# Transformer blocks (FFN, attention, FFN) on eight cores: score banks that rotate with the FFN's, in runs of two and three steps

**Profile.** How to read it: one execution, slowest core, us unless ns; L and a number is a source line. 1 busy time by engine, 2 the same in 40 slices (tenths; PEclk the granted TensorE clock), 3 DMA queues, 4 the chain that set the end, 5 groups by cost and what they waited for, 6 DMA issues and landing times.

```text
span 2972.7 us, 65594 instructions; the slowest of 8 cores (2968.1 to 2972.7 us)
## 1 busy us (share of the span) xinstructions
PE 2926.4 (98%) x24594; PEld 1650.4 (56%) x24874; DVE 1058.9 (36%) x1863; ACT 1418.4 (48%) x1570; POOL 314.4 (11%) x559
## 2 busy tenths in 40 slices
PE   7999999999999999999999999999999999999999
PEld 5445866544464464554654446446455465444588
DVE  6333222454423424424345443342442434212111
ACT  2111000223777778778732377777877772111100
POOL 2010200100010010110110001101011011000011
PEclk9999999999999999999999999999999999999999
DMA  8986867775465364573677546436447366111142
GB/s 263 273 205 174 198 182 226 215 191 165 152 191 156 128 183 148 154 210 102 173 230 191 165 157 191 155 129 175 157 141 213 112 178 177 40 43 38 63 144 92
DMA packets 225378, 481.42 MB, mean 162 GB/s; under 512 B 92336, under 2 KB 141744, under 8 KB 215152
## 3 DMA queue, kind: packets, MB, share of 16 engines
q1 hardware_dynamic: 204736, 401.94, 46.5%
q0 software_dynamic: 20336, 75.25, 8.5%
HBM read 386.94 MB, written 83.89 MB: 158 GB/s over the span
## 4 chain that ended last, share of the span: by engine, by line
PE 95%; DMA 2%; issue 1%; DVE 1%; ACT 0%; SPq 0%; DVEq 0%; ACTq 0%; POOLq 0%
PE psF L603 22%; PE psS L603 21%; PE psF L643 11%; PE psV L643 10%; PE psV L1368 10%; PE psS L1351 9%; PE psS L1093 7%; PE psV L1111 2%; PE psS L1111 2%; DMA wint<-L_ffn_w_up 1%; DMA rb<-L_attn_x 0%; PE psV L1073 0%; DMA x1s<-rb 0%; PE psF L523 0%; DVE thb L697 0%
## 5 line engine op out<-in xcount | busy, mean ns | idle before, releaser
L1389 ACT ACTIVATE eb<-psS,cb 128x1024 bf16<-128x1024 f32 x1024 | 1085.2, 1110 | 344.6 <-PE psS L1351 344.5
L674 ACT ACTIVATE thb<-psS 128x512 f32<-128x512 f32 (+1 forms) x198 | 115.8, 585 | 651.6 <-PE psS L603 646.6
L1368 PEld LDWEIGHTS psV<-Vs,eb 128*128 128x128 bf16 x8192 | 281.3, 97 | 198.0 <-issue 187.8
L603 PE MATMUL psF<-xall,wus 128*128 128x512 bf16 x1454 | 371.5, 379 | 6.9 <-DVE hsb L705 2.4
L603 PE MATMUL psF<-xall,wgs 128*128 128x512 bf16 x1442 | 368.9, 379 | 5.2 <-issue 0.3
L603 PE MATMUL psS<-xall,wgs 128*128 128x512 bf16 (+1 forms) x1550 | 361.5, 373 | 7.3 <-DVE wgs L744 2.9
L643 PE MATMUL psF<-wds,hsb 128*128 128x256 bf16 x3072 | 368.6, 273 | 0.0
L603 PE MATMUL psS<-xall,wus 128*128 128x512 bf16 (+1 forms) x1556 | 362.5, 373 | 4.0 <-DVE hsb L705 2.2
L1368 PE MATMUL psV<-Vs,eb 128*128 128x65 bf16 x8192 | 336.9, 193 | 0.0
L643 PE MATMUL psV<-wds,hsb 128*128 128x256 bf16 x3048 | 333.6, 273 | 1.3 <-DVE rb L713 1.3
L643 PEld LDWEIGHTS psV<-wds,hsb 128*128 128x128 bf16 x3048 | 298.1, 98 | 36.9 <-issue 1.8
(11 more groups left out here) (89 smaller groups left out, 1752.4 us busy)
## 6 DMA issues: line engine op xcount, KB each, us to landing
wgs<-wgT SPq DMA_DIRECT2D x120, 512.0 KB, 4.4
wus<-wuT SPq DMA_DIRECT2D x120, 512.0 KB, 5.6
wds<-wdT SPq DMA_DIRECT2D x40, 1536.0 KB, 10.3
rb<-L_attn_x SPq DMA_DIRECT2D x64, 256.0 KB, 7.5
x1s<-rb POOLq DMA_DIRECT2D x64, 256.0 KB, 5.7
xb<-x1s SPq DMA_DIRECT2D x32, 512.0 KB, 7.3
wgs<-w SPq DMA_DIRECT2D x32, 512.0 KB, 5.2
wus<-w SPq DMA_DIRECT2D x32, 512.0 KB, 5.4
```

Source lines behind the costliest of these rows:

```text
L603: inst = e.matmul(out[:, 0:n], w[:, o:o + 128], xall[:, xo:xo + n], start=(dc == 0), stop=(dc == 7))
L674: e.activation(th, gate_bank(u, j)[:, 0:n], AF.Silu, scale=QS).then_inc(s_gc, 1)
L1368: inst = e.matmul(bank(psV, par)[:, qt * 65:(qt + 1) * 65], eb[:, (i % NE) * 1024 + par * 512 + qt * 128: (i % NE) * 1024 + par * 512 + (q ...
L1389: e.activation(eb[:, (i % NE) * 1024:(i % NE + 1) * 1024], psS[:, (i % 2) * 1024:(i % 2 + 1) * 1024], AF.Exp, bias=cb8[:, hp:hp + 1], scal ...
```

**Old kernel.**

| what | value |
| --- | --- |
| time, median of 3 runs | 2972.44 us (lowest 2969.53) |
| the profiled execution | 2974.29 us; span of its slowest core 2972.7 us |
| TensorE busy | 2926.4 us, 98% |
| ScalarE, VectorE busy | 1418.4 us (48%), 1058.9 us (36%) |
| TensorE on the chain that ended last | 95% |
| granted TensorE clock | 1.00 on all eight cores |
| attention of sequence 0, 710 to 1490 us | TensorE 774.06 us, ScalarE 592.55 us, VectorE 290.44 us, DMA share 0.53 |
| attention of sequence 1, 1720 to 2480 us | TensorE 753.85 us, ScalarE 575.94 us, VectorE 281.45 us, DMA share 0.55 |
| last unit, 2620 to 2900 us | TensorE 279.11 us, DMA share 0.23 |
| HBM read and written | 386.94 MB, 83.89 MB |

**Reference program.**

```python
def ffn(x, wg, wu, wd):              # weights are int32, dequantized by 1/127
    h = silu(x @ wg.T) * (x @ wu.T)  # 1024 -> 3072
    return h @ wd.T                  # 3072 -> 1024

x = x + 0.5 * ffn(layernorm(x), w_gate, w_up, w_down)      # x: 16 x 2048 x 1024, float32
# attention: xn = layernorm(x) * g + b; q, k, v = xn @ W + b; 16 heads of 64
# softmax(q k^T / 8) v, no mask
x = x + attention(layernorm(x))
x = x + 0.5 * ffn(layernorm(x), w_gate, w_up, w_down)      # the same weights again
```

**Patch.** There are now three pairs of banks (two of psS, and psF). They go around between scores and FFN: a run of attention has two or three steps; a run of three takes the pair that the FFN used, once the FFN's results are copied out of it, and the FFN goes on in the pair of the run's first step, once its exponential is taken, which for that step is done in two halves with semaphores of their own. In a run of three, all but the last held value step go ahead of the scores. 196 runs per sequence, 120 of them with three steps, in place of 256. The runs of three are put at ticks where a gate or a down block has just ended. Attention is spread over 2560 ticks of five FFN units (2200 of four before), for which the first 512-token unit of the second FFN of sequence 0 moves ahead of the projections of sequence 1. The second FFN of sequence 1 is two units of 512 tokens and one of 1024. The gate's copy and the residual come some ticks earlier in VectorE's order, the projections no longer wait for the last residual, and the last store waits are on the DMA queue's engine. The core of the diff:

```diff
--- before.py
+++ after.py
@@ -26,11 +26,9 @@
 
 KV = 66
 NE = 6
-LAG = 2
-HEAD = 80
-TAIL = 24
+HEAD = 88
+STEP_TICKS = 2560
 
 
 def after(e, sem, value):
@@ -143,9 +141,11 @@
     units = [Unit("F", 0, 0, 0, G=1536, from_int=True), Unit("F", 0, 3, 1536)]
     units += [Unit("Q", 0, g, 512 * g) for g in range(4)]
     units += [Unit("F", 1, g, 512 * g, shared=True, chain=(g == 0)) for g in range(4)]
+    units += [Unit("F", 0, 0, 0, ffn=1, shared=True)]
     units += [Unit("Q", 1, g, 512 * g) for g in range(4)]
-    units += [Unit("F", 0, g, 512 * g, ffn=1, shared=True, chain=(g == 0)) for g in range(4)]
-    units += [Unit("F", 1, 0, 0, G=2048, ffn=1)]
+    units += [Unit("F", 0, g, 512 * g, ffn=1, shared=True, chain=(g == 1)) for g in range(1, 4)]
+    units += [Unit("F", 1, g, 512 * g, ffn=1, shared=True) for g in range(2)]
+    units += [Unit("F", 1, 2, 1024, G=1024, ffn=1)]
     t = j = J = Q = R = 0
     for u in units:
         u.t0, u.j0, u.J0, u.Q0, u.R0 = t, j, J, Q, R
@@ -168,7 +168,7 @@
         return True
     if u.kind == "Q" and u.g == 1:
         return True
-    return u.G == 2048 and 4 <= l < 8
+    return u.G == 1024 and 4 <= l
 
 
 def pe_count(t):
@@ -228,13 +228,113 @@
 
 
 START = [before_unit(lambda u, s=s: u.chain and u.s == 1 - s) + HEAD for s in range(2)]
-FIRST = 8
-STEP_TICKS = 4 * UNITS[-2].n_ticks() - HEAD - TAIL
-def ticks_of(i):
-    spread = STEP_TICKS - FIRST
-    return spread * (i + 1) // 512 - spread * i // 512 + (FIRST if i == 0 else 0)
+def make_bursts(most):
+    clean = []
+    for g in range(5):
+        clean += [576 * g + 16 * i + 8 for i in range(24)]
+        clean += [576 * g + 384 + 24 * m for m in range(1, 9)]
+    at, i, bursts, runs = HEAD, 3, [(0, 3)], []
+    while i < 512:
+        left = 16 - i % 16
+        want = HEAD + STEP_TICKS * i // 512
+        near = min((c for c in clean if c >= at + 8), key=lambda c: abs(c - want), default=0)
+        if left % 2:
+            good = left == 3 or abs(near - want) <= 8
+        else:
+            good = left >= 6 and abs(near - want) <= 8 and most >= 2
+        if good:
+            to, steps, most = near, 3, most - 1
+        else:
+            to, steps = max(want, at + 6), 2
+        bursts.append((i, steps))
+        runs.append(to - at)
+        at = to
+        i += steps
+    runs.append(HEAD + STEP_TICKS - at)
+    return bursts, runs
+THREES = sum(steps == 3 for _, steps in make_bursts(512)[0])
+BURSTS, RUNS = make_bursts(THREES - THREES % 6 - 1)
+assert all(i // 16 == (i + steps - 1) // 16 for i, steps in BURSTS)
+class Banks:
+    def __init__(self):
+        self.step = {}
+        self.before = {}
+        self.gate = {}
+        self.up = {}
+        self.down = {}
+        self.early = {}
+        self.done = {}
+        for s in range(2):
+            self.fill(s)
+    def fill(self, s):
+        chain = next(u for u in UNITS if u.chain and u.s == 1 - s)
+        first = UNITS.index(chain)
+        ticks = [(u, *t) for u in UNITS[first:first + 5] for t in u.ticks()]
+        cur, need, last = 2, 0, {}
+        n = {"gate": 0, "up": 0, "down": 0}
+        fresh = False
+        def take(table, key, c):
+            nonlocal fresh
+            table[key] = (cur, need, fresh)
+            if fresh:
+                self.early[need - 1] = c
+            fresh = False
+        def run(lo, hi):
+            for u, what, i, k in ticks[lo:hi]:
+                if what == "gu":
+                    j = u.j0 + i
+                    if k == 0:
+                        take(self.gate, j, 0)
+                    if k == 8:
+                        take(self.up, j, 1)
+                    n["gate"] += k == 7
+                    n["up"] += k == 15
+                else:
+                    if k == 0:
+                        take(self.down, u.R0 + i, (u.R0 + i) % 2)
+                    n["down"] += k == 23
+        run(0, HEAD)
+        at = HEAD
+        for (i, steps), ticks_here in zip(BURSTS, RUNS):
+            for q in range(steps):
+                p = (cur + 1 + q) % 3
+                self.step[s, i + q] = p
+                self.before[s, i + q] = last.get(p)
+                last[p] = i + q
+            if steps == 3:
+                self.done[s, i + 2] = dict(n)
+                cur = (cur + 1) % 3
+                need = 512 * s + i + 1
+                fresh = True
+            run(at, at + ticks_here)
+            at += ticks_here
+        assert cur == 2
+        run(at, len(ticks))
+BANKS = Banks()
+HALVES = sorted(BANKS.early)
 
 
 def pairs(units):
...
@@ -550,14 +650,26 @@
 
 
 
+    def pair_bank(p, c):
+        return bank(psF, c) if p == 2 else bank(psS, 2 * p + c)
     def gate_bank(u, j):
-        return bank(psF, 0) if u.shared else bank(psS, 2 * (j % 2))
+        return pair_bank(BANKS.gate[j][0], 0) if u.shared else bank(psS, 2 * (j % 2))
 
     def up_bank(u, j):
-        return bank(psF, 1) if u.shared else bank(psS, 2 * (j % 2) + 1)
+        return pair_bank(BANKS.up[j][0], 1) if u.shared else bank(psS, 2 * (j % 2) + 1)
 
     def down_bank(u, R):
-        return bank(psF, R % 2) if u.shared else bank(psV, R % 2)
+        return pair_bank(BANKS.down[R][0], R % 2) if u.shared else bank(psV, R % 2)
+    def await_exponents(e, place):
+        pair, need, first = place
+        if first:
+            e.wait_ge(s_eh, HALVES.index(need - 1) + 1)
+        else:
+            after(e, s_exp, need)
 
     def ffn_pe(e, u, pv, nx):
         nb, h = 1 if u.shared else 2, hidden_of(u)
@@ -581,6 +693,8 @@
                         await_input(e, u, tok // 128, (tok + n) // 128)
                     if j >= nb:
                         e.wait_ge(s_gc, j - nb + 1)
+                    if u.shared:
+                        await_exponents(e, BANKS.gate[j])
                     if i == 0 and after_shared:
                         if u.shared:
                             e.wait_ge(s_do, u.R0 - 1)
...
@@ -632,6 +748,8 @@
                     if R >= 2:
                         e.wait_ge(s_do, R - 1)
                 a = k // 12
+                if u.shared and k == 0:
+                    await_exponents(e, BANKS.down[R])
                 last = nx is None and i == u.nd - 1
                 out = down_bank(u, R)[:, a * 256:(a + 1) * 256]
                 if last and a == 1:
...
@@ -687,9 +805,6 @@
             hc, tok, n = u.pieces[i]
             o = hidden_at(u, hc) + tok
             out = h[:, o:o + n]
-            if u.G == 2048 and hc == 16 and tok == 0:
-                for c in range(4):
-                    e.wait_ge(d_xo[c], 16 * 8)
             t = thb[:, sl * 512:sl * 512 + n]
             if u.shared:
                 js = j - SHARED_J0
@@ -756,7 +871,7 @@
             elif what == "gu":
                 if k == 1 and i >= 1:
                     hidden(i - 1)
-                if k == 9 and u.shared:
+                if k == 7 and u.shared:
                     j = u.j0 + i
                     e.wait_ge(s_g, j + 1)
                     e.tensor_copy(gsb[:, (j % 2) * 512:(j % 2 + 1) * 512],
...
@@ -788,7 +903,7 @@
                 if u.chain:
                     bound_dve(e, 1 - u.s, i, k)
             elif what == "dn":
-                if k == 0 and i >= 1:
+                if k == 0 and i >= 1 and not u.shared:
                     residual(i - 1)
                 if k == 1 and i == 0:
                     hidden(u.nu - 1)
...
@@ -955,6 +1056,15 @@
                     transpose(e, nx.t0 + i - 1)
                     if not u.from_int:
                         x_load(e, nx.t0 + i + 3)
+                if nx is None and i == u.nd - 1 and k in (2, 12):
+                    d = i - 2 + (k == 12)
+                    R = u.R0 + d
+                    r0 = u.row + (d % u.tp) * 256
+                    e.wait_ge(s_do, R + 1)
+                    e.dma_start(out_d.ap()[u.s][r0:r0 + 256, 768:1024].rearrange(
+                        "(a p) t -> p a t", p=128),
+                        rb[:, (R % 4) * 512:(R % 4 + 1) * 512].rearrange(
+                            "p (a t) -> p a t", a=2)).then_inc(d_last[k == 12], 16)
                 if nx is None and i == u.nd - 1 and k == 23:
                     sl = (N_R - 1) % 4
                     for a in range(2):
@@ -963,6 +1073,12 @@
                         e.dma_start(out_d.ap()[u.s][r0:r0 + 128, 768:1024],
                                     rb[:, sl * 512 + a * 256:sl * 512 + (a + 1) * 256]
                                     ).then_inc(d_end, 16)
+                    for c in range(2):
+                        e.wait_ge(d_last[c], 16)
+                    for c in range(4):
+                        e.wait_ge(d_ro[c], 16 * ((N_R - 1 - c) // 4 + 1
+                                                 - (1 if c in [(N_R - q) % 4 for q in (1, 2, 3)]
+                                                    else 0)))
                     e.wait_ge(d_end, 32)
             yield
...
@@ -1083,7 +1199,6 @@
                     if i == 0:
```

(79 more changed lines are left out.)

28 lines of the change are left out of this document (6 added, 22 removed).

**Effect.** The edit cost 3.9% of the run time.

| kernel | time, us | ratio to the kernel before (95% interval) |
| --- | --- | --- |
| before | 2972.44 | 1 |
| after | 3085.01 | 1.0391 (1.0371 to 1.0412) |

The account below looks back on a forecast made before the run. The prediction took TensorE as the limit in the attention stage (busy 774 of 780 us) and summed 2972 - 25 - 2 + 10 + 1 = 2956 us, range 2943 to 2982.

Parts of the forecast that it names:

- The saving: Attention runs on TensorE: 0.21 us for going in and out of scores, 2 x 60 fewer runs, 25 us saved.
- many of the 240 triple runs just fit and some wait 0.1 to 0.2 us: I take 10 us: Runs of three, third step's scores after the gate's copy (0.96 us) and FFN's restart: 10 us added in all.
- about when half an exponential is out: FFN's restart after a run of three: about 1.3 us after, roughly when half an exponential is out.
- The strongest case that was set against the forecast: Each triple run waits 0.3 us for copy or exponential: 240 x 0.3 = 72 us, kernel 3018 us; no separate chance.
- ScalarE has room (76% of the stage): Attention stage: ScalarE, busy 593 of 780 us, was taken to have room.
- More dense single-pair FFN, without attention between, costs 1 or 2 us: FFN stretches without attention between: 1 or 2 us by waits like the seven on the hidden product; 1 in the sum.
- the cost of weight traffic in the last pass: Last FFN pass: weights are read more often, at DMA shares that stay moderate, costing nothing.
- The waits before the projections: Two TensorE waits on the residual ahead of the projections, 2.8 us, mostly go; 2 us saved in the sum.

**Why the prediction was wrong.**

The forecast was 2956 us in a range of 2943 to 2982; the kernel took 3085.01. The main cause of the loss is the run of three steps itself: such a run takes its third pair of PSUM banks from the FFN and gives the FFN another pair back, in the middle of TensorE's stream, and TensorE stands still for both hand-overs. With every run of attention cut back to two steps, and all the rest of the change kept, the kernel took 2984.79 us, so about 100 of the 113 us are the runs of three and what they do to the runs behind them. The other 12 us go with the new list of units: waits of TensorE on down weights (11.8 us in that kernel) and a lower granted clock behind them (0.93 over 50 us, twice: 7 us), less the 2.8 us saved ahead of the projections and some 4 us that are not placed.

Below, a slot is the time from one matmul's start to the next one's: 0.215 us for 512 columns, 0.23 us for the pair of score matmuls of one step.

1. The saving held. The forecast read 0.21 us for going in and out of a run's scores from the starts of groups in the profile before, and 25 us for 120 fewer runs. In the kernel with two steps per run each run costs those 0.21 us (0.10 into the scores, 0.11 from two slots of 0.215 to the values' start 0.54 us later), and a run of three pays them once too (0.32 us from its third scores to the values, for a slot of 0.215). The Trainium skill, "TensorEngine Tiling (Array Packing)", Key Properties, says that changing the tiling mode drains TensorE. The trace agrees in so far as the stream stops where scores, on 64 rows of the array, and matmuls on 128 rows meet; no run here sets this apart from the semaphore waits at the same places.

2. The step that failed: "many of the 240 triple runs just fit and some wait 0.1 to 0.2 us: I take 10 us". In a run of three, the third step's scores go to banks that the FFN has just used, so the gate must be copied out of them first. The forecast had this copy done 0.96 us after the last gate matmul, which is right (0.27 + 0.69 us), and took that moment for the start of the third step's scores. They start 1.32 us after the last gate matmul: 0.15 us more from VectorE's end to TensorE's start, and 0.21 us for two further semaphore waits, long fulfilled, that TensorE goes through only after the first is released. With the three waits in another order (and the first piece of the exponential short, 3052.71 us for 3077.04), the copy's last, the start moved to 1.11 us; behind a down block, where the residual's wait had been last and was now second, it moved from 1.18 to 1.28 us. So 0.10 us for each wait. The Trainium skill, "Advanced Engine Details and Errata", Network/Comms, gives 50 to 100 ns for a sequencer's reading of a semaphore; an estimate by its upper end would be 0.2 us for the two. The 0.21 us of the trace agree with that end.

3. The other hand-over, the bank pair that the FFN gets back once half an exponential has been taken out of it, was put at nothing: the FFN would go on "about when half an exponential is out". The FFN goes on no sooner than 1.38 us after the run's first scores (0.55 to the start of the exponential, 0.63 for its half, 0.2 to TensorE), in every run with two value steps ahead (medians), against 1.03 that two steps of scores and two of values take in the kernel with two steps per run (1.06 in the run of three with both pieces short). The two waits overlap, and so neither shows its price alone: with copy and residual cut to an eighth and the rest left out the kernel took 3071.29 us (14 less), with the first piece of the exponential cut to a quarter 3077.04 (8 less), with both about 3024 (60 less). The strongest case that was set against the forecast had this mechanism right, a wait for the copy or for the exponential in each run of three, but with 0.3 us per run and no further cost: 3018 us, 67 us too low. By the starts, the runs of three lose 0.35 us behind a gate and two value steps (146 runs), 0.58 behind a gate and one (36) and 0.39 behind a down block (56): 51 + 21 + 22 = 94 us, an estimate from medians.

4. The forecast priced runs of three and left out the runs of two behind them. The second step of such a run of two takes the bank pair whose exponential ScalarE does last, and starts 0.42 to 0.49 us after the first step, not 0.23: 88 such runs lose about 23 us (mean 0.33 us behind down matmuls x 48, 0.19 behind gates x 40). "ScalarE has room (76% of the stage)" was an average; what counted was when the third exponential ends.

5. "More dense single-pair FFN, without attention between, costs 1 or 2 us" was mis-sized: it missed some 12 us of waits on down weights and 7 us of lower clock. A shared unit with no attention between its down blocks leaves 10.5 us for 1.5 MB of down weights. These take 9.8 us to land in the median among other traffic, but 14.2 us in the load that was waited for longest, and TensorE waited 13.6 us in three places (11.8 us in the kernel with two steps per run). Behind these waits the granted clock fell, to 0.93 over 50 us at the end of either attention stage, which is 7 us more. The forecast looked for the cost of weight traffic in the last pass, where no wait on weights is listed. The waits before the projections, 2.8 us, went as forecast.

The sum is then 2972 - 25 - 3 + 94 + 23 + 14 + 7 = 3082 us; 3 us of the measured 3085 are not placed. A third step that needs no bank of the FFN, which would save the switches without the hand-overs, was not tried.

**What to carry to other kernels.**

A saving per switch of a stream is worth only as much as the hand-over that pays for it: before two users of TensorE swap PSUM banks in mid-stream, write down both loops (last matmul, copy's end, signal, every wait passed, next matmul; and the same for the bank given back) and compare each with the work that TensorE has in between, since even 0.3 us, 240 times, is more than this change could save. Put the wait that will be fulfilled last behind the others. And judge such gaps by starts, not by the table of waits: the table listed about 44 us of the hand-overs' waits (50 with the rows that name no partner) where about 117 us were lost.

**What the runs showed of the hardware.**

- Semaphore waits ahead of a matmul cost 0.10 us each, though fulfilled, if they come after the one that held it: 0.36 us from the end of the gate's copy to the scores with two behind it, 0.25 us from the residual's end with one behind it, 0.15 us with none. The same three waits, in two orders, show all of it.
- Cutting a PSUM copy from 512 to 64 columns shortened it from 0.69 to 0.23 us, and the exponential from 512 to 128 columns from 0.68 to 0.37: short pieces keep a fixed part, so halving an operation to hand over a bank sooner gives less than half (the exponential of 1024 columns takes 1.12 us, that of 512 columns 0.68 in the mean).
- Two waits that overlap hide most of each other's price: 14 and 8 us alone, 60 together.
- The granted clock fell to its lower level (0.51 in 1665 to 1671 us) right behind a wait of TensorE of 6.5 us, and the same happened in the kernel with two steps per run; the kernel before, without these waits, has 1.00 in both attention stages.
